# Two SAGE layers and one attention layer on a graph: two PSUM banks for the spread scores, the block add in mid-step, later clearing of semaphores, the last attention steps shared anew

## What was changed

1. In the attention the scores are spread over two PSUM banks, not three. The third, `psum[6]`, holds copies of the constant rows (`iota20`, `iota16`, the bias), the reciprocals, and DVE's share of the exponentials, and DVE reads its second operand there. The last needs one more copy per step.
2. In the first SAGE stage the block add stands after seven gathers of the following round, not at the end of the round.
3. Semaphores of a stage are cleared during the next stage. The indices of the first steps of each SAGE stage and the first edges of the sort are loaded during the stage before (the second SAGE stage finds its indices in place). The first attention list is loaded, exchanged and decoded in the second SAGE stage.
4. In the last attention step ACT scales 3 of 18 chunks (before: 14), in the one before it 10; DVE scales the rest.

```diff
+    def clear(sp, S):
+        for one in all_of(S):
+            sp.sem_clear(one)
...
+            for j in range(2):
+                load_idx(sp, S2, j, j)
+                load_dst(sp, S2, j, j)
+                load_edges(sp, j, j)
...
-    finish(S1)
...
-                def body(R, j, ahead):
+                def body(R, j, ahead, more):
                     wait_here(pool, S["idx"][j], (R + 1) * 16)
                     wait_here(pool, S["rows_used"][j], R + 1)
                     for k in range(CHUNKS):
+                        if k == ADDED_AT and not j and not last:
+                            add_block(R + 1, R)
                         pool.indirect_dma_start(
                             out=G[:, j, k, 0:D], out_offset=None, in_=msg[0:NODES, :],
                             in_offset=bass.IndirectOffsetOnAxis(ap=idx[:, j, k:k + 1], axis=0)
                         ).then_inc(gathered[j], 16)
-                    if j and not last:
-                        wait_here(pool, S4["sorted"], pool.snap(R + 2))
-                        wait_here(pool, GS["slots"], pool.snap(R * 16 + 16))
-                        pool.indirect_dma_start(
-                            out=slot_rows, out_offset=bass.IndirectOffsetOnAxis(ap=slot_i[:, 0:1], axis=0),
-                            in_=rows_sorted[:, :], in_offset=None, compute_op=ALU.add).then_inc(GS["slots"], 16)
+                def add_block(done, added):
+                    wait_here(pool, S4["sorted"], pool.snap(done))
+                    wait_here(pool, GS["slots"], pool.snap(added * 16 + 16))
                     pool.indirect_dma_start(
                         out=slot_rows, out_offset=bass.IndirectOffsetOnAxis(ap=slot_i[:, 0:1], axis=0),
                         in_=rows_sorted[:, :], in_offset=None, compute_op=ALU.add).then_inc(GS["slots"], 16)
...
+                for sems in spent:
+                    clear(sp, sems)
+                if last:
+                    sp.wait_ge(S5["tables"], 1)
+                    for j in range(RING):
+                        load_rec(sp, j, j)
...
-                each_step(pe, sage_rounds(pe), 2, body)
+                each_step(pe, sage_rounds(pe), 2, body, (lambda: exchange_raw(pe, 0, 1)) if last else None)
...
-    pown, pedge, pOT, pbc, pagg = psum[0][:, 0:3 * NS], psum[0][:, 256:256 + 3 * NS], psum[2:4], psum[4:7], psum[7]
+    pown, pedge, pOT, pbc, pagg = psum[0][:, 0:3 * NS], psum[0][:, 256:256 + 3 * NS], psum[2:4], psum[4:6], psum[7]
+    row20, row16 = psum[6][:, 0:P], psum[6][:, P:P + HI]
+    pr_dve = psum[6][:, 144:144 + BY_DVE * HEADS].rearrange("p (k h) -> p k h", h=HEADS)
+    rden_row = psum[6][:, 176:176 + HEADS]
+    bias_row = psum[6][:, 256:256 + D]
...
                 dve.tensor_tensor(OH[:, n, :, :],
                                   rel[:, n, :].unsqueeze(2).to_broadcast([P, ACHUNKS, P]),
-                                  iota20[:, :].unsqueeze(1).to_broadcast([P, ACHUNKS, P]),
+                                  row20.unsqueeze(1).to_broadcast([P, ACHUNKS, P]),
                                   ALU.is_equal).then_inc(S3["onehot"][n], 1)
...
-                dve.tensor_reduce(cmax[:, k, :], pbc[k % 3][:, :].rearrange("p (h e) -> p h e", h=HEADS),
+                dve.tensor_reduce(cmax[:, k, :], pbc[k % 2][:, :].rearrange("p (h e) -> p h e", h=HEADS),
                                   axis=AX.X, op=ALU.max).then_inc(S3["chunk_max"], 1)
...
+                if scores:
+                    weights = pr_dve
+                    dve.tensor_copy(pr_dve, pr[:, BY_ACT:, :]).then_inc(S3["p_dve"], 1)
+                    dve.wait_ge(S3["p_dve"], done)
+                else:
+                    weights = pr[:, by_act:, :]
+                dve.tensor_tensor(G[:, j, by_act:, 0:D].rearrange("p k (h o) -> p k h o", h=HEADS),
+                                  G[:, j, by_act:, 0:D].rearrange("p k (h o) -> p k h o", h=HEADS),
+                                  weights.unsqueeze(3).to_broadcast([P, ACHUNKS - by_act, HEADS, HD]),
                                   ALU.mult).then_inc(S3["V_dve"], 1)
...
-                bank = pbc[k % 3]
-                if k >= 3 or not isinstance(first, int) or first:
-                    pe.wait_ge(S3["chunk_max"], kept(pe, first + (k - 2)))
+                bank = pbc[k % 2]
+                if k >= 2 or not isinstance(first, int) or first:
+                    pe.wait_ge(S3["chunk_max"], kept(pe, first + (k - 1)))
...
-    BY_ACT = ACHUNKS - BY_DVE
-    SUM_ORDER = list(range(BY_ACT, ACHUNKS)) + list(range(BY_ACT))
+    BY_ACT, BY_ACT_NEXT_TO_LAST, BY_ACT_LAST = ACHUNKS - BY_DVE, 10, 3
```

More of the change, by code:

```diff
@@ L29 @@
 GE = P * CHUNKS
+ADDED_AT = 7
 GROUPS = -(-EDGES // GE)
@@ L75, in semaphores, with all_of, release @@
         return made
[L77 to L83, removed]
+    def all_of(S):
+        return [one for sem in S.values() for one in (sem if isinstance(sem, list) else [sem])]
+    def clear(sp, S):
+        for one in all_of(S):
+            sp.sem_clear(one)
+    def release(S):
+        for one in all_of(S):
+            nc.release_semaphore(one)
     G1 = semaphores("gather1", [], ["rows"])
@@ L209, in relu_and_store, with load_idx, load_dst, load_edges @@
         act.dma_start(rt, y[:, D:2 * D]).then_inc(S["stored"], 16)
+    SAGE_SEMS = (["rel", "start", "moved", "shifted", "summed", "merged", "clip", "rcount", "mean", "mean_transposed",
+                             "meanT", "lin", "o", "squares", "norm", "norm_clip", "rnorm", "h", "h_transposed", "hT", "projected",
+                             "biased", "y", "stored", "x1", "stats", "mv", "var", "std", "rstd", "shift", "feats"],
+                    ["idx", "dst", "rows_used", "onehot", "root"])
+    S2 = semaphores("sage1", *SAGE_SEMS)
+    S4 = semaphores("sort", ["begun", "tile", "low", "member", "member_n", "member_sum", "key", "alike", "before", "same_before", "earlier",
+                             "picked", "rank", "slot", "has", "run", "at", "slots", "valued", "placed", "row_sums",
+                             "sorted"], ["edges"])
+    edges = sb("edges", [P, 2, 3, CHUNKS], i32)
+    slot_i = sb("slot_i", [VT, 1], i32)
+    rows_sorted = sb("rows_sorted", [VT, P])
+    def load_idx(sp, S, g, j):
+        sp.dma_start(idx[:, j, :], src_g[bass.ds(g, 1), :, :].rearrange("a p k -> (a p) k")).then_inc(S["idx"][j], 16)
+    def load_dst(sp, S, g, j):
+        sp.dma_start(dst[:, j, :], dst_g[bass.ds(g, 1), :, :].rearrange("a p k -> (a p) k")).then_inc(S["dst"][j], 16)
+    def load_edges(sp, g, j):
+        sp.dma_start(edges[:, j, :, :].rearrange("p n k -> p (n k)"),
+                     sort_g[bass.ds(g, 1), :, :].rearrange("a p k -> (a p) k")).then_inc(S4["edges"][j], 16)
     S1 = semaphores("first", ["w", "w_late", "ident", "iota", "const", "tri", "zero", "zeroed", "srcs", "dsts", "chain",
@@ L285, in _ @@
             sp.wait_ge(S1["w_late"], 16 * n_of["w_late"])
+            for j in range(2):
+                sp.wait_ge(S2["idx"][j], 16)
+                sp.wait_ge(S2["dst"][j], 16)
+                sp.wait_ge(S4["edges"][j], 16)
         @block.gpsimd
@@ L345, in _ @@
                                    channel_multiplier=1).then_inc(S1["const"], 1)
+            pool.wait_ge(S4["begun"], 2)
+            pool.wait_ge(S1["zeroed"], 48)
+            pool.indirect_dma_start(
+                out=slot_rows, out_offset=bass.IndirectOffsetOnAxis(ap=slot_i[:, 0:1], axis=0),
+                in_=rows_sorted[:, :], in_offset=None, compute_op=ALU.add).then_inc(GS["slots"], 16)
         def norm_dve(dve, j, nth, loads):
@@ L642, in tables3, with sage @@
         link(dve.tensor_scalar(no_top[:, :], same_tile[:, :], -2.0 * NEG, 2.0 * NEG, ALU.mult, ALU.add))
-    def sage(msg, rts, wl, last, gathered):
-        S = S2
+    def sage(S, spent, msg, rts, wl, last, gathered):
         per_store = 48 if last else 32
@@ L672, in _ @@
                 if not last:
-                    wait_here(pool, GS["slots"], pool.snap(rounds * 16 + 32))
+                    add_block(rounds + 2, rounds + 1)
+                if not last:
+                    wait_here(pool, GS["slots"], pool.snap(rounds * 16 + 48))
             @block.sync
             def _(sp):
[L677 to L683, removed]
                 def load_root(rows, j):
@@ L688, in load_root, with body @@
                         sp.dma_start(xw[:, j, :], x[rows, :]).then_inc(S["root"][j], 16)
[L690 to L699, removed]
                 rows0 = window(sp, 0)
                 load_root(rows0, 0)
-                if not last:
+                if last:
+                    for j in range(2):
+                        sp.sem_inc(S["idx"][j], 16)
+                        sp.sem_inc(S["dst"][j], 16)
+                for sems in spent:
+                    clear(sp, sems)
+                if last:
+                    sp.wait_ge(S5["tables"], 1)
+                    for j in range(RING):
+                        load_rec(sp, j, j)
+                else:
```

(113 more changed lines are left out.)

106 lines of the change are left out of this document (40 added, 66 removed).

## The computation

```python
def sage_conv(x, src, dst, W_proj, b_proj, W_l, b_l, W_r):
    xp = relu(x @ W_proj + b_proj)
    aggr = segment_sum(xp[src], dst) / maximum(counts, 1)[:, None]
    out = aggr @ W_l + b_l + x @ W_r
    return out / maximum(norm(out), EPS)

h = maximum(layernorm(x), 0)
x = x + sage_conv(relu(sage_conv(h, src, dst, ...)), src, dst, ...)
h = maximum(layernorm(x), 0)
feats = einsum('nf,hfo->hno', h, W)                  # 4 heads of 64
z = s_self[:, row] + s_neigh[:, col]                 # row = src, col = dst
e = where(z > 0, z, 0.2 * z) * edge_weight
alpha = softmax of e over the edges of one row       # with the row's maximum taken off
x = x + relu(segment_sum(alpha * feats[:, col], row) + bias)
```

## Baseline

| what | value |
|---|---|
| median of three | 3841.77 us (3841.61 to 3848.17) |
| the profiled execution: time, span | 3833.4 us, 3831.6 us |
| busy share: PE, DVE, ACT, POOL | 70%, 63%, 34%, 68% |
| SAGE gathers `G<-msg,idx` (L655) | x1664, 1579.6 us busy, mean 949 ns |
| attention gathers `G<-msg,gidx` (L1108) | x882, 949.7 us busy, mean 1077 ns |
| block adds `slots_d<-rows_sorted` (L662) | x32, 103.2 us idle before them |
| `cmax<-bank` (L1250) | x882, mean 683 ns |
| busy in 400 to 800 us (first SAGE stage): PE, DVE, POOL | 290.24, 291.62, 278.71 us |
| busy in 2700 to 3200 us (attention): PE, DVE, ACT, POOL | 393.75, 414.85, 352.04, 389.72 us |
| granted PE clock in these two stretches | 0.91, 0.90 |
| first gather of first SAGE, second SAGE and attention stage | after the first add at 238.5 us; 1470.77 us; 2557.19 us |

### Its profile

One profiled execution on the slowest core, in us unless ns is written; L12 is line 12 of the kernel. 1 busy time (PEld: TensorE's weight loads), 2 busy tenths in 40 slices (PEclk: granted clock), 3 DMA queues, 4 the chain that ended last, 5 costly groups with the idle time before them and its releaser, 6 DMA issues. The chain is left out here.

```text
span 3831.6 us, 58490 instructions
## 1 busy us (share of the span) xinstructions
PE 2683.4 (70%) x15548; PEld 2044.0 (53%) x15548; DVE 2409.0 (63%) x6649; ACT 1311.9 (34%) x4587; POOL 2600.4 (68%) x2615
## 2 busy tenths in 40 slices
PE   4667676777777774666666766736777777777777
PEld 1235565555555553555555555525666666666665
DVE  3467777777777773333333333327888888888886
ACT  5521111111111111111111111115766767666776
POOL 1037767676767664777777777747777777777773
PEclk9889998989898997888888888867988889999998
DMA  4234444444444443555555555534444344444442
GB/s 130 84 112 121 113 113 117 114 116 113 117 115 115 115 114 85 136 138 138 137 136 138 138 136 138 139 79 109 109 108 110 106 108 106 107 108 107 107 108 55
DMA packets 299193, 439.99 MB, mean 115 GB/s; under 512 B 119906, under 2 KB 217358, under 8 KB 299022
## 3 DMA queue, kind: packets, MB, share of 16 engines
q0 software_dynamic: 126432, 337.34, 33.6%
q1 hardware_dynamic: 125678, 65.89, 6.3%
q10 hardware_dynamic: 47040, 36.27, 2.9%
HBM read 381.81 MB, written 57.44 MB: 115 GB/s over the span
## 5 line engine op out<-in xcount | busy, mean ns | idle before, releaser
L655 POOL DMA_INDIRECT G<-msg,idx x1664 | 1579.6, 949 | 543.1 <-issue 498.4
L943 PE MATMUL bank<-G,OH 128*128 128x257 f32 x3328 | 968.7, 437 | 406.1 <-DMA G<-msg,idx 405.9
L1108 POOL DMA_INDIRECT G<-msg,gidx x882 | 949.7, 1077 | 309.3 <-issue 253.2
L943 PEld LDWEIGHTS bank<-G,OH 128*128 128x128 f32 x3328 | 693.6, 219 | 541.5 <-DMA G<-msg,idx 412.7
L1500 ACT ACTIVATE G<-G,pr 128x64 f32<-128x64 f32 x2744 | 665.3, 341 | 0.0
L1250 DVE TENSOR_REDUCE cmax<-bank 128x4 f32<-128x512 f32 x882 | 600.2, 683 | 35.1 <-PE bank L1577 32.8
L1589 PE MATMUL bank<-G,OH 128*128 128x260 f32 x1764 | 594.1, 451 | 6.5 <-DVE G L1402 3.9
L1577 PE MATMUL bank<-mixedT,sel 108*128 108x128 bf16 x3528 | 373.7, 237 | 107.6 <-DVE cmax L1250 61.8
L1577 PEld LDWEIGHTS bank<-mixedT,sel 108*128 108x128 bf16 x3528 | 283.0, 106 | 249.0 <-DVE cmax L1250 100.7
L873 DVE TENSOR_TENSOR o<-bank,root 128x256 f32<-128x256 f32 x128 | 54.0, 422 | 531.7 <-PE bank L1004 531.7
L1589 PEld LDWEIGHTS bank<-G,OH 128*128 128x128 f32 x1764 | 333.0, 218 | 34.5 <-ACT G L1500 7.8
(11 more groups left out here) (257 smaller groups left out, 3730.6 us busy)
## 6 DMA issues: line engine op xcount, KB each, us to landing
G<-msg,idx POOLq DMA_INDIRECT x1664
root<-root SPq DMA_DIRECT2D x128, 128.0 KB, 2.2
xw<-in_x SPq DMA_DIRECT2D x117, 128.0 KB, 2.1
G<-msg,gidx POOLq DMA_INDIRECT x882
msg<-y ACTq DMA_DIRECT2D x64, 130.0 KB
msg<-y ACTq DMA_DIRECT2D x64, 128.0 KB
root<-y ACTq DMA_DIRECT2D x64, 128.0 KB
x<-x1n ACTq DMA_DIRECT2D x64, 128.0 KB
```

The lines of the kernel that those rows point to most:

```text
L655: pool.indirect_dma_start(out=G[:, j, k, 0:D], out_offset=None, in_=msg[0:NODES, :], in_offset=bass.IndirectOffsetOnAxis(ap=idx[:, j, k:k ...
L943: ins = pe.matmul(pagg[j][:, 0:D + 1], OH[:, j, k, :], G[:, j, k, 0:D + 1], start=(k == 0), stop=False)
L1108: pool.indirect_dma_start(out=G[:, j, k, 0:D + HEADS], out_offset=None, in_=msg3[0:NODES, :], in_offset=bass.IndirectOffsetOnAxis(ap=gidx[ ...
```

## On the chip

Run time went down by 4.9%.

| | before | changed |
|---|---|---|
| median, us | 3844.42 (3841.61 to 3848.17, 4 runs) | 3655.64 (3648.71 to 3660.99, 4 runs) |
| ratio of the two, 95% interval | | 0.9507 (0.9488 to 0.9527) |
| span of the profiled execution, us | 3831.6 | 3654.3 |
| busy share PE, DVE, ACT, POOL | 70%, 63%, 34%, 68% | 73%, 66%, 36%, 68% |

The account below looks back on a forecast made before the run. The prediction took POOL, issuing gathers back to back, to bound both changed stretches. Terms of 93, 98, 23 and perhaps 5 us, 219 us in all, taken from 3842 gave about 3625 us, range 3588 to 3690 us.

Parts of the forecast that it names:

- The add: First SAGE stage: placed seven gathers later, each of 32 block-add waits shrinks from 3.40 to 0.3 us, 93 us less.
- The attention step: Attention: without the stretched gather, a step falls from 24.95 to 22.9 us, 98 us less over 48 steps.
- The evidence for POOL's lead: Attention: 624.2 us of gathers and 175.8 us between them make exactly 800 us, so POOL sets the step.
- The starting point: Attention before the change: a step costs 24.95 us, with one gather a step stretched to 3.27 us.
- its own work needs about 21.4 us: Attention: DVE waits 3.5 us a step for gathers, so its work needs about 21.4 us.
- The price of the second bank: Attention: two PSUM banks instead of three add perhaps 0.5 to 1 us of waits for PE.
- The stage borders: Clearing, index loads and the first list's decoding leave three borders, some 5 to 12 us each, 23 us less.
- The last two steps: End of the attention: the new sharing of the last two steps gives perhaps 5 us.
- The risk named: Attention: PSUM operands don't spare gathers, two-bank lock-step makes 30 us a step, about 3975 us; chance of slower 0.02.

## Review

### Why the prediction was right, and where its terms were off

The prediction gave 3625 us with a range of 3588 to 3690 us; measured were 3655.64 us. Its direction, its two main mechanisms and its range held; the gain came out at 189 us in place of 219 us.

**The main causes of the gain.** POOL, which issues the gathers, set the pace of both stretches, and the change gave it back two kinds of lost time. In the first SAGE stage it had waited 103.2 us over 32 block adds for rows still being sorted; with the add seven gathers later the wait was 12.8 us over 33 adds. With only the place of the add put back the kernel took 3738.9 us, 83 us more. In the attention DVE built its one-hot matrix from two SBUF operands, and in nearly every step one gather that began meanwhile took 2.73 us on average (3.37 us at most) in place of 0.95. A second one, begun during DVE's multiplication of the gathered rows by the exponentials, took 1.56 us on average. With only the one-hot operand put back to SBUF the kernel took 3721.3 us, 66 us more, and the gathers begun beside that operation took 2.93 us on average. Add and operand together are 149 of the 189 us; by the traces the multiplication's operand (0.39 us a step, some 18 us) and the stage borders (some 17 us) make most of the rest. The Trainium skill, SBUF — State Buffer, section "SBUF: two separate sides", says that of a VectorE operation with two SBUF inputs and a GpSimd operation that reads SBUF, the one that starts first holds the port pair shared by the two engines for its whole instruction, and the other waits. The traces agree: in the kernel before, all 45 gathers begun during the one-hot operation ended 0.80 to 0.83 us after it, and with one operand in PSUM, beside the same operation of 2.54 us, none of 94 gathers took over 0.97 us. The other direction, DVE waiting for a gather that began first, does not show in DVE's durations: the multiplication took 1.21 or 1.22 us in 45 of 47 steps of the kernel before, with a gather under way at its start in 24 of them.

**The add (term: 93 us).** Right in mechanism, and close in size. The prediction took 3.0 us of waiting off each of 32 adds and took it that PE and DVE could follow. The idle time fell by 90.4 us, and DVE and PE, now busy for 80% and 78% of the time from 400 to 1200 us, followed. From the first to the last gather of the stage the kernel gained 87 us, and with the add alone put back it lost 83 us.

**The attention step (term: 98 us, from 24.95 to 22.9 us a step).** Right in its mechanism, too large in its size: 75 us over the first 47 of 48 steps. The prediction held that POOL alone set the step, with 18 gathers each, that freed of the held-up gathers it would need 18 x 1.25 = 22.5 us, and that DVE and PE would come close to that. Four things were off.
- The evidence for POOL's lead. The prediction took it from busy time and idle time adding up to "exactly 800 us"; on an engine that runs nothing but gathers these two always add up to the window. What shows the lead is the kind of idle time: 164.9 of 175.8 us were the 0.30 us between two gathers, and only 10.9 us were waits for other engines.
- The starting point. 24.95 us is POOL's pace in one window; over 47 steps the mean was 24.77 us. That overstates the term by about 9 us. And one held-up gather of 3.27 us does not make the step: two in most steps, of 2.73 and 1.56 us on average, do (22.5 us and the time they lose come to 24.7 us). The change removed both.
- The step "its own work needs about 21.4 us" for DVE. It took the 3.5 us that DVE waited for gathers off the step and called the rest its work. As executed work that is about right: in the changed kernel DVE was busy for 728.3 of 800 us, 21.1 us a step. But the waits behind it grew. With 4 of 18 gathers left out and three banks, where neither gathers nor the missing bank hold DVE up, the step was still 22.38 us: freed of one wait, DVE met the next, PE's spreads (48.4 us in 800 us, against 17.1 us before). Idle time of one kind can't be taken off a step as if nothing stood behind it.
- The price of the second bank, foreseen as 0.5 to 1 us. Measured 0.66 us a step, 29 us over the kernel, between two kernels with 4 of 18 gathers left out that differ in the banks and in where the constants lie. It was added to a floor (21.4 us, and 0.2 for the new copy) that was 0.8 us too low, so POOL's 22.5 us seemed to be the limit. Measured were 23.17 us a step, with POOL waiting 26.2 us in 800 for PE; with two banks and 4 gathers fewer it was still 23.05 us.

**The stage borders (term: 23 us).** About 17 us by the traces; no run put this part back alone. The start gave 5.7 us, and from the last gather of the first SAGE stage to the first of the second it was 38.7 us before and 31.0 after, 7.7 less. The attention's first gather gained 6.7 us from the last store of the stage before it (10.9 to 4.2 us), but the last steps of that stage took 3.1 us more between their last gather and that store, so 3.6 us stayed.

**The last two steps (term: a gain of 5 us).** Wrong in sign. The stretch from the start of the last step but one grew from 43.7 to 49.6 us; with the old sharing put back it was 44.7 us. The prediction gave no working for this gain and no place to PE's order of work. In the changed kernel PE takes 10.2 us for the row sums of the last step but one, in one block after all spreads, and only then does the first work of the last step; with the old sharing most of these sums stand between the spreads, and that first work came 23.0 us into the step in place of 27.4 us. Whether the order of the sums or the shares cost it was not tried apart, and 5 us can't be seen in the kernel's time (3654.46 us with the old sharing).

**The risk named.** The prediction feared that two banks might put PE and DVE in lock-step, each waiting for the other at every bank, while POOL stayed slow. With two banks alone the kernel before took 3842.2 us against 3851.1 us: the lock-step was real (38.0 us of waits in place of 17.1) but hid behind the gathers.

The gain in the attention is thus a trade. A bank taken from the spreads costs about 30 us once POOL no longer leads, and pays for itself, since it holds the operands that free POOL: the 47 steps became 75 us shorter all the same. Three banks with the constants in PSUM were not tried: no bank is left that PE doesn't write at the same time. The Trainium skill, PSUM — Partial Sum Buffer, section "PSUM bank collisions raise a hardware error", says that two different engines on one bank and 32-partition quadrant at the same time raise an error; no run here shows it.

### What to carry to other kernels

Where one engine issues work back to back, look in its timeline for the few instructions that are longer than their like, and for what runs beside them: here a single operand moved to another memory was worth 66 us of 3655. A wait of that leading engine for something that will be ready a few instructions later is cured by placing it those few instructions later. And before a bottleneck's new pace is taken as the new step, ask for the pace of the next engine with all its own waits in it, best by a run in which the first one has less to do. Before one long instruction of a timeline goes into a sum, count them all: their mean and number can be another than those of the one in view.

### What was not expected

- A lost PSUM bank was free (ratio 0.9976) in the kernel that POOL led, and cost 29 us in one that it did not: the same edit has two prices.
- The granted PE clock rose where PE was busier. From 400 to 1200 us it was 0.95 in the changed kernel with PE busy for 625.4 us, and 0.91 with the add put back and PE busy for 581.7 us. PE's single waits for gathers were shorter in the first (3.7 us at most, against 6.3 us).
- What a held-up gather takes depends on when it begins. In the kernel before, 89 gathers began during the one-hot operation or the multiplication and took over 1.1 us, from 1.18 to 3.37 us; each of them ended 0.80 to 0.83 us after DVE's operation. Gathers already under way for more than 0.1 us when either began took 1.09 us at most. So a short operation can hold up a gather too: one begun 0.37 us before the end of the multiplication took 1.20 us.
